# Attention 1 and 2: the table of heads made once in the first block, the other buffers set inside the stage's own block

## What was changed

`pick` is allocated once for the whole program and filled by GpSimd in the first block, behind its other constants. To make room, `x2` and `xx2i` of the first block lie over parts of `xt_main` and no longer have memory of their own. In attention 1 and 2 the set block is gone. GpSimd sets `stack` and `va` (by three memsets that don't overlap) at the head of its program in the pipeline's block, on the new semaphore `blank`; VectorE sets `hn_st`, `at1`, `neg` and the small constants of attention 1 at the head of its own.

```diff
+        pick = sb("pick", [P, H, T], BF16)
...
-                x2 = tsb("x2", [P, PAIRS, R])
-                xx2i = tsb("xx2i", [P, PAIRS, R])
+                x2 = early_t[:, 3072:4096].rearrange("p (q j) -> p q j", j=R)
+                xx2i = early_t[:, 2048:3072].rearrange("p (q j) -> p q j", j=R)
...
                         for j, scale in enumerate((1 / 24, 1 / 120, 2.0)):
                             nc.gpsimd.tensor_scalar(i2_half[:, j, :], i2[:, :], scale, None, ALU.mult).then_inc(stacked, 1)
-                        pool.wait_ge(stacked, 6)
+                        nc.gpsimd.memset(pick[:, :, :], 0.0).then_inc(stacked, 1)
+                        for n, r in enumerate(range(0, P, 32)):
+                            pool.wait_ge(stacked, 7 + n)
+                            nc.gpsimd.tensor_copy(pick[r:r + H, :, :], ident[r:r + H, r:r + H].unsqueeze(2).to_broadcast([H, H, T])).then_inc(stacked, 1)
+                        pool.wait_ge(stacked, 11)
...
-                pick = tsb("pick", [P, H, T], BF16)
...
-                with nc.Block() as block:
-                    @block.vector
-                    def _(dve):
-                        nc.vector.memset(hn_st[:, :, :, :], 0.0).then_inc(S["set_done"], 1)
-                        nc.vector.memset(at1[:, :], 1.0).then_inc(S["set_done"], 1)
-                        nc.vector.memset(va[:, :, :, :], 0.0).then_inc(S["set_done"], 1)
-                        nc.vector.memset(stack[:, :, :, :, :], 0.0).then_inc(S["set_done"], 1)
-                        nc.vector.memset(neg[:, :, :], 0.0).then_inc(S["set_done"], 1)
-                        nc.vector.memset(pick[:, :, :], 0.0).then_inc(S["set_done"], 1)
...
-                        nc.vector.memset(va[:, :, :, DH:DH + 1], 1.0).then_inc(S["set_done"], 1)
-                        for r in range(0, P, 32):
-                            mm = nc.vector.tensor_copy(pick[r:r + H, :, :], ident[r:r + H, r:r + H].unsqueeze(2).to_broadcast([H, H, T]))
-                        mm.then_inc(S["set_done"], 1)
-                        dve.wait_ge(S["set_done"], 12 if rms else 20)
...
+                        nc.gpsimd.memset(stack[:, :, :, :, :], 0.0).then_inc(S["blank"], 1)
+                        nc.gpsimd.memset(va[:, :, :, 0:DH], 0.0).then_inc(S["blank"], 1)
+                        nc.gpsimd.memset(va[:, :, :, DH + 1:32], 0.0).then_inc(S["blank"], 1)
+                        nc.gpsimd.memset(va[:, :, :, DH:DH + 1], 1.0).then_inc(S["blank"], 1)
+                        pool.wait_ge(S["blank"], 4 * l)
                         drive(nc.gpsimd, step)
...
+                        nc.vector.memset(hn_st[:, :, :, :], 0.0).then_inc(S["set_done"], 1)
+                        nc.vector.memset(at1[:, :], 1.0).then_inc(S["set_done"], 1)
+                        nc.vector.memset(neg[:, :, :], 0.0).then_inc(S["set_done"], 1)
+                        if rms:
+                            for s in range(2):
+                                nc.vector.tensor_scalar(gq[:, s * H:(s + 1) * H], gain[:, 2 + s:3 + s].to_broadcast([P, H]), DH ** 0.5, None, ALU.mult).then_inc(S["set_done"], 1)
+                            nc.vector.memset(guess[:, 0:1], -0.5 * math.log(2.0) * (257 - 127 + 0.043)).then_inc(S["set_done"], 1)
+                            nc.vector.memset(guess[:, 1:2], 1.5).then_inc(S["set_done"], 1)
+                        dve.wait_ge(S["set_done"], 7 if rms else 10)
                         drive(nc.vector, step)
```

More of the change, by code:

```diff
@@ L977, in program @@
                  "midp_done low_done hi_done lo_done qs_mm qs_done ks_mm ks_done s_mm max_done neg_done q2_mm q2_done st_mm exp_done "
-                 "pv_mm ot_done back_mm rsum_done at_done at_mm at_ev proj_mm upd_done x_new stat_done aggr_done var_new rstd_new ms_done set_done ng_mm ng_done ln_done newt_done").split()
+                 "pv_mm ot_done back_mm rsum_done at_done at_mm at_ev proj_mm upd_done x_new stat_done aggr_done var_new rstd_new ms_done set_done blank ng_mm ng_done ln_done newt_done").split()
         S = {k: sem("a_" + k) for k in names}
```

## The program it belongs to

```python
def _L2_cond_ref(x, c, g1, g2, qkv_w, qkv_b, qg, kg, ...):
    ...
    h = modulate(rmsnorm(x, g1, D), scale_msa, shift_msa)
    qkv = h @ qkv_w.T + qkv_b
    q, k, v = (qkv[0], qkv[1], qkv[2])          # 16 heads of 9
    q = rmsnorm(q, qg, HEAD_DIM)
    k = rmsnorm(k, kg, HEAD_DIM)
    q = q * HEAD_DIM ** (-0.5)
    attn = jax.nn.softmax(jnp.einsum('bhqd,bhkd->bhqk', q, k), axis=-1)
    o = jnp.einsum('bhqk,bhkd->bhqd', attn, v)
    o = o.transpose(0, 2, 1, 3).reshape(B, N, D)
    x = x + gate_msa[:, None, :] * (o @ proj_w.T + proj_b)
    h2 = modulate(rmsnorm(x, g2, D), scale_mlp, shift_mlp)
    x = x + gate_mlp[:, None, :] * (gelu(h2 @ fc1_w.T + fc1_b) @ fc2_w.T + fc2_b)
# the fourth layer: the same with layernorm, no norm of q and k, and 4 experts in place of the MLP
```

## Where the time went without the edit

| what | value |
|---|---|
| time, median of 3 runs | 1643.5 us |
| the profiled execution's own time | 1642.23 us |
| its span | 1640.4 us |
| PE busy | 1370.2 us (84%) |
| DVE busy | 1119.8 us (68%) |
| ACT busy | 768.6 us (47%) |
| POOL busy | 651.2 us (40%) |
| set block of attention 1, its first instruction to the first of the pipeline | 599.43 to 610.78 us |
| set block of attention 2, the same | 1011.92 to 1023.26 us |
| mean granted clock of TensorE over the span | 0.93 |

### Profiler output for the unedited kernel

How to read it: one execution, slowest core, us unless ns; L and a number is a source line. 1 busy time by engine, 2 the same in 40 slices (tenths; PEclk the granted TensorE clock), 3 DMA queues, 4 the chain that set the end, 5 groups by cost and what they waited for, 6 DMA issues and landing times. The chain is left out here.

```text
span 1640.4 us, 37835 instructions
## 1 busy us (share of the span) xinstructions
PE 1370.2 (84%) x13177; PEld 1077.3 (66%) x13177; DVE 1119.8 (68%) x3181; ACT 768.6 (47%) x1751; POOL 651.2 (40%) x1001
## 2 busy tenths in 40 slices
PE   6797688778857956888886795799998799999998
PEld 3675367667646844666665684577776588887777
DVE  5786799999956855998986675588887633233222
ACT  2364122222213316988895231698987333333331
POOL 0255244444432316777773231344453322222220
PEclk9988899998988975999999798699999799999999
DMA  3701111111111000000000100100000000000000
GB/s 118 242 2 56 65 16 17 16 18 16 16 34 41 0 32 28 2 1 0 0 2 2 58 0 13 47 2 0 0 1 3 1 8 8 1 6 8 8 8 15
DMA packets 88367, 37.37 MB, mean 23 GB/s; under 512 B 71215, under 2 KB 84595, under 8 KB 87223
## 3 DMA queue, kind: packets, MB, share of 16 engines
q1 hardware_dynamic: 87334, 33.51, 7.9%
q10 hardware_dynamic: 930, 2.50, 0.4%
HBM read 30.65 MB, written 5.35 MB: 22 GB/s over the span
## 5 line engine op out<-in xcount | busy, mean ns | idle before, releaser
L1316 DVE TENSOR_REDUCE a_rmax<-bank 128x8 f32<-128x1024 f32 x128 | 156.5, 1223 | 27.6 <-PE bank L1090 24.6
L807 POOL TENSOR_TENSOR h_pv_prod<-h_pv_prod,h_v 128x1728 f32<-128x1728 f32 x32 | 111.4, 3480 | 158.1 <-ACT h_pv_prod L874 158.1
L843 PE MATMUL bank<-h_pv_prod,ident 128*128 128x160 f32 x1024 | 151.6, 308 | 2.4 <-POOL h_pv_prod L807 2.4
L843 PEld LDWEIGHTS bank<-h_pv_prod,ident 128*128 128x128 f32 x1024 | 146.6, 197 | 4.4 <-DVE h_out L952 1.8
L1797 PE MATMUL bank<-w_main,m_hid 128*128 128x144 f32 x1024 | 146.8, 298 | 0.0
L1843 ACT ACTIVATE m_hid<-bank 128x512 f32<-128x512 f32 x144 | 85.5, 598 | 124.7 <-PE bank L1782 124.6
L1196 ACT ACTIVATE a_pt<-bank 128x512 f32<-128x512 f32 x256 | 136.5, 582 | 7.3 <-PE bank L1101 6.2
L1797 PEld LDWEIGHTS bank<-w_main,m_hid 128*128 128x128 f32 x1024 | 132.9, 195 | 9.7 <-issue 0.8
L1903 DVE SCALAR_TENSOR_TENSOR m_upd<-bank,m_wts,m_upd 128x144 f32<-128x144 f32 x96 | 30.8, 363 | 133.4 <-PE bank L1797 133.4
L1545 ACT ACTIVATE m_hid<-bank 128x512 f32<-128x512 f32 (+1 forms) x80 | 47.7, 597 | 110.6 <-PE bank L1458 110.5
L1297 POOL TENSOR_TENSOR a_stack<-a_rest,a_stack 128x144 bf16<-128x144 f32 x128 | 57.3, 471 | 95.9 <-ACT a_stack L1247 95.9
(11 more groups left out here) (390 smaller groups left out, 3878.4 us busy)
## 6 DMA issues: line engine op xcount, KB each, us to landing
gate_all<-gates_dram SPq DMA_DIRECT2D x6, 2304.0 KB, 8.5
x_all<-in_x SPq DMA_DIRECT2D x1, 2304.0 KB, 9.6
turned<-h_out SPq DMA_DIRECT2D x32, 72.0 KB, 5.4
h_y<-turned SPq DMA_DIRECT2D x32, 72.0 KB, 1.9
out<-x_all SPq DMA_DIRECT2D x8, 288.0 KB, 2.5
gate_all<-in_skew SPq DMA_DIRECT2D x1, 2048.0 KB
x_all<-in_ada SPq DMA_DIRECT2D x1, 1296.0 KB
w_main<-in_main ACTq DMA_DIRECT2D x1, 1226.0 KB
```

What stands on the lines that cost most here:

```text
L807: return eng.tensor_tensor(pv_prod[:, u, k, :, 0:DH], pv_prod[:, u, k, :, DH].unsqueeze(3).to_broadcast([P, n, H, DH]), vv[:, u, k.start * ...
L843: mm = nc.tensor.matmul(b_sum[w][:, 0:H * (DH + 1)], ident[:, :], pv_prod[:, w, k, :, :].rearrange("p h d -> p (h d)"), start=(k == 0), st ...
L1316: nc.vector.tensor_reduce(rmax[:, 8 * half:8 * half + 8].rearrange("p (j c) -> p c j", c=2), s_pair, AX.X, ALU.max).then_inc(S["max_done"], 1)
```

## A guess before measuring

The prediction took VectorE, working alone in the two set blocks, to hold up the kernel: 22.7 - 1.8 - 1.2 - 0.5 = 19.2 us saved, giving 1624.3 us, between 1616 and 1632 us.

## Measured

Faster: a run takes 0.89% less time than it did.

The changed kernel takes 1629.01 us (median of 4 runs, 1628.25 to 1629.11) beside 1643.59 us for the kernel before (4 runs): 14.6 us less, a ratio of 0.9911 (95% interval 0.9894 to 0.9929). The forecast was 1624.3 us, in a range of 1616 to 1632 us.

What follows compares the result with a forecast made beforehand.

Steps and rivals of the forecast that it cites:

- the whole set block lay on the path: Attentions 1 and 2: only VectorE works during set blocks of 11.35 and 11.34 us, all on the path, together 22.7 us.
- the clock: TensorE's granted clock, 0.50 until about 652 us, still falls in the attentions; widest term, some 4 us either way.
- The table off the path in the first block: First block: GpSimd makes the table in some 10 us, within 38.0 us of idle time; 0.5 us charged for disturbing VectorE.
- The opening of a stage: Attentions 1 and 2: VectorE keeps 1.1 and 0.7 us before the first tile; GpSimd's lateness is charged 0.6 us a stage.
- GpSimd's sets: Head of each stage: GpSimd sets stack and values, about 4 us for 4,100 words, late by about 0.3 to 0.8 us.
- the slow stretch: TensorE's time at granted clock 0.50, until about 652 us, expected to move along with the earlier start.
- The way to a slower kernel: Clock stays low 25 us longer in each stage, costing about 25 us in all: 1649 us; slower given 3 in 100.

## Afterwards

### Why the prediction was right, and where it was 5 us off

**Main cause.** VectorE no longer works alone for 11.35 us ahead of each of the two attentions. From VectorE's first memset of the stage to GpSimd's first difference (`lo`, the low part of the first tile, which the first projection needs) it was 13.94 us in both; it is 7.42 and 5.90 us now. These openings shrank by 14.56 us in all, and the measured gain is 14.6 us (1643.59 to 1629.01 us); the 398 us between the two openings stayed within 0.3 us. The table of heads is most of it: with the table alone made once, and the other sets left in a block of their own on VectorE, the kernel took 1631.81 us, 10.7 us less than the 1642.55 us of the kernel before beside it. Removing that last block and giving GpSimd its share shortened the openings by about 3 us more (16.45 to 13.32 us).

**That the whole set block lay on the path** was right, and so was the direction: with the table gone from it, the openings were 11.4 us shorter and the time 10.7 us. That the time fell inside the range of 1616 to 1632 us is in part luck: the range was made wide for the clock, and the miss came from the openings, whose terms were given almost no spread.

**The table off the path in the first block: right, with its cost put too high.** It was estimated at 10 us of GpSimd and measured 9.4 us, inside an idle time that fell from 38.0 to 28.4 us. 0.5 us had been charged for disturbing VectorE. VectorE's last large operation there (a 128 x 512 product into `u`) began at 153.78 us before, and in the seven profiles that have the table at 153.50 to 155.82 us. In the kernel whose gates are loaded later in attention 1 and 2, and whose first block is that of the changed kernel, it was 154.04 us. The charge doesn't show. In the changed kernel's profile that block ended 2 us later; most of this arose between 97 and 103 us, where TensorE's granted clock was at 0.50 (1.2 GHz) for longer (a mean of 0.50 over 96 to 100 us, against 0.91 before). As kernels with the same first block differ by this much too, it isn't put down to the change.

**The opening of a stage: the term that was mis-sized.** The prediction had `lo` come 4.3 us after the stage opens in attention 1 (1.1 us to the first tile, 2.6 us to `lo`, 0.6 us late) and 3.9 us in attention 2. It measured 7.42 and 5.90 us: 3.1 and 2.0 us more, together 5.1 us; the time was missed by 4.7 us. Two causes, each shown by a run:

- *GpSimd's sets were longer.* They were taken as about 4 us, for 4,100 words; they took 5.8 us, because the memset of `stack` ran on 4,096 elements of 2 bytes in 3.51 us. The count fits VectorE's memset of the same buffer before the change, which ran on 2,048 words in 1.76 us. Written as words, GpSimd's took 1.80 us. In a kernel where nothing held VectorE (the next point), that shortened the openings by 1.78 us each (5.58 to 3.80 us and 5.89 to 4.11 us). This is the larger part, 3.6 us.
- *GpSimd's memset held VectorE.* Operations of VectorE that the prediction left at their old length took far longer: in attention 1 `gq` (the scaled gains of q and k) 3.03 us in place of 0.18 us and the first tile 1.76 us in place of 0.34 us, and the first tile 3.25 us in attention 2, each until a memset of GpSimd ended. It is neither the transfer of the gates nor the start of the block: with the transfer moved away the same rows showed 3.03 and 1.76 us again, and with the sets held back until the first tile was written that tile took 0.35 us and the second one 2.22 us. With `gq` and the first tile written by an operation with two tensor inputs, and all else equal, they took 0.19 and 0.35 us beside the running memset, and the opening of attention 1 fell from 7.42 to 5.58 us. In attention 2 it stayed (5.90 to 5.89 us), since GpSimd's own sets ended last there. So the hold cost 1.8 us.

With both causes away the openings took 3.80 and 4.11 us, 20.0 us less than before, where the prediction had 19.7 us for the two stages; that kernel took 1621.45 us, 21.7 us less than the kernel before beside it (1643.17 us). The 1.8 us by which the time fell further than the openings is not explained. The two causes come to 5.4 us, a little over the 5.1 us by which the openings were missed, as the rest of an opening was 0.3 us shorter than thought (7.9 us for both stages, where 8.2 us had been put down).

The Trainium skill describes such a hold in "SBUF — State Buffer", section "Who interferes with whom": VectorE and GpSimd share one pair of ports, an instruction of VectorE in a mode that uses both its ports takes it whole or waits whole, whoever issued first goes first, and `tensor_scalar` is among the ops that can. The traces agree: the operation ends with the memset, and a shorter memset held it for less (with the memset at 1.80 us it took 1.32 us, with the memset at 3.51 us 3.03 us). By the same section an instruction with two SBUF inputs contends only with a GpSimd instruction that reads; the 0.35 us of the two-input form beside a memset agrees.

On the size of a memset the Trainium skill says in "VectorE: DVE Perf Modes", section "Zero memsets can be issued as uint32 (trn2)", that VectorE's memset of zero over 2-byte elements can be issued at 4 bytes an element. VectorE's row agrees (2,048 words, 1.76 us); GpSimd's memset of the same buffer showed 4,096 elements and 3.51 us.

**The clock.** The prediction said that TensorE would still be idle for nearly 7 us, that its clock would fall all the same, and that the slow stretch would move along with the start. The idle time before the first product was 17.1 us before and 10.5 us after the change in attention 1, longer than said because VectorE was held; with both causes away it was 6.4 us. In all three kernels the granted clock was 0.50 (1.2 GHz) over the opening. In attention 1 it rose 41.3 us after the first product, against 41.6 us before, so that step was right there. The way to a slower kernel, a longer stretch at the low clock, didn't occur.

### What to carry to other kernels

When sets are handed to an engine that idles, take their length from that engine's own rows and for the element size it will use: here VectorE's memset of a 2-byte buffer ran on words (1.76 us), GpSimd's on single elements and twice as long (3.51 us). Look also at what the neighbour runs meanwhile: a TENSOR_SCALAR of VectorE from SBUF to SBUF, of a few hundred ns, here became nearly as long as GpSimd's memset beside it (3.25 us of 3.51 us), and moving the memset moved the hold to the next such operation (2.22 us). And before sharing out a block of sets, look for the part that is the same every time: here making that part once was three quarters of the gain. That share holds for the change as made: with both causes away, sharing out the other sets would be worth 8.5 us of the openings (16.45 to 7.91 us), beside the 11.4 us of the table.

### What the runs showed of the hardware

- GpSimd's memset held VectorE's TENSOR_SCALAR from SBUF to SBUF for its whole rest (up to 3.25 us for an operation of 0.35 us). In the same stretches it did not hold VectorE's MEMSET (0.17 us), its TENSOR_SCALAR from PSUM (0.41 us) or its SCALAR_TENSOR_TENSOR with two inputs in SBUF (0.35 us). In the first block, VectorE's TENSOR_SCALAR on 64 x 1 elements kept its 0.27 us beside GpSimd's memset of the table.
- GpSimd's memset took 0.86 to 0.88 ns an element, whether of 2 or 4 bytes (3.51 us for 4,096 of 2 bytes, 1.80 us for 2,048 of 2 bytes and for 2,048 of 4). The smaller ones over parts of `va` took more for an element (1.27 us for 1,408 and 0.68 us for 576, of 4 bytes).
- A transfer that ran at 318 GB/s over the opening changed no duration on VectorE (3.03 and 1.76 us with it and without it).
